# Decoder layer: the biases of cross attention are added on VectorE and GpSimd instead of by matmuls

## Chip, cores, metric

One core of one Trainium2 chip runs the whole program in one launch. The metric is device time in microseconds, the median of three runs for the kernel before. All arithmetic is fp32 but for two small routing matmuls in bf16.

## The reference

`x` is 64 sequences of 64 tokens by 256 features, 4096 rows in all; `ctx_2048` has the same shape. One decoder layer, each part on a layer norm of `x` and added to `x`:

```
x = x + attn(layernorm(x))                     # linear attention, 16 heads, feature maps, causal
x = x + xattn(layernorm(x), ctx_2048)
x = x + ffn(layernorm(x))                      # RMS norm, mixture of 32 experts, top 4, and a shared expert

def xattn(q, c):                               # q, c: rows x 256
    Q = (q @ Wq.T + bq).reshape(rows, 16, 16)  # 16 heads of 16, for each row
    K = (c @ Wk.T + bk).reshape(rows, 16, 16)
    V = (c @ Wv.T + bv).reshape(rows, 16, 16)
    score = Q @ K.T                            # 16 x 16 per row: head against head
    attn = softmax(score) @ V
    return attn.reshape(rows, 256) @ Wo.T + bo
```

The four bias vectors have 256 elements each and are not zero.

## The kernel before

The 4096 rows are 32 tiles of 128 rows. The first part of the program takes the tiles through a software pipeline (`pipeline`, `step`): in step n the stages A0, A1, A2, B, T1, T2, C1, C2 work on the tiles n-0 to n-7. A0 to A2 are the self attention, B and T1, T2 the cross attention, C1 and C2 the shared expert and the choice of experts. There are 39 steps: steps 0 to 9 are written out, steps 10 to 31 are a hardware loop of 11 turns with two steps each, steps 32 to 38 are written out again. After it the experts are run over gathered rows, and the results are gathered per token; the change touches none of that.

Every engine has its own `step` function, which issues that engine's instructions in a fixed order written by hand, and engines wait for each other by semaphores (`st.wait(name, lag)`). So an instruction that waits holds up all that stand behind it in the step function of its engine. PSUM banks are shared by hand as well: `TA` holds the value projection of self attention and then key and value of cross attention; `S[:, 1]` the transposed attention output and then Q; `S[:, 2]` the output projection; `KK` the scores.

What the change touches, in the order of a step:

- TensorE: `bias(bank, b)` is a matmul of the identity with a bias row broadcast to 128 partitions (`b_x`), which starts an accumulation (L505). `project` follows with two matmuls that add to it (L509). It stands in three places: ahead of the output projection W_o (stage C1, L541), ahead of key and value (stage A2, L604, 512 columns), ahead of Q (stage B, L616). Each fp32 matmul shows as two instructions. The bias of the output projection is issued before TensorE waits for `attT_ok`.
- ScalarE: at the start of its step it copies key and value out of `TA` into the padded buffers `k_p` and `v_p` (L756 and the helper's L731, signal `kv_cp`). Behind the norm of the next tile (`xn`) and ahead of the exponential of the scores (L818) it copies Q out of `S[:, 1]` into `q_p` (L731, signal `Q_cp`). Behind that stand the copies `hT` and `xT`.
- VectorE: its step begins with the transposes and the statistics `st_b`, `mv_b` of stage B (ScalarE makes `x1n` of them, and TensorE transposes it first thing in the cross attention of the step). Later come the residual sum of C1 (L999), the statistics of A0 (`st_a`, `mv_a`, L1077, L1080), then routing values of C2, then maximum and subtraction of the scores of T1 (L1094, L1097, signal `scm_ok`), and last the top 8 of C1 (L1103), which wait for the gate projection and ScalarE's `eg`.
- GpSimd: sends the token numbers to lists in DRAM by indirect DMA (L1272), two before and two after the sum `resid + y` of C1 (L1285).
- `resid` holds the rows of all tiles, between the stages too.

Of the kernel before, what the change touches and what calls it, by code (L numbers as in the profile page):

```python
# [24 lines left out]
ALU = mybir.AluOpType  # L25
# [5 lines left out]
D = 256  # L31
H = 16
DK = D // H
KC = D // P
# [11 lines left out]
def decoder_layer_kernel(nc, a, out):  # L46
# [24 lines left out]
    with ExitStack() as ctx:  # L71
# [6 lines left out]
        def sem(name):  # L78
# [3 lines left out]
        ident = sb("ident", [P, P])  # L82
# [18 lines left out]
        W_q = sb("W_q", [P, KC, D])  # L101
        W_o = sb("W_o", [P, KC, D])
        b_x = sb("b_x", [P, 4, D])
# [8 lines left out]
        lent = w2[:].rearrange("p e d -> p (e d)")  # L112
# [3 lines left out]
        prod = lent[:, 4096:8192].rearrange("p (n c) -> p n c", n=4)  # L116
# [23 lines left out]
        x1T = sb("x1T", [P, KC, P])  # L140
        c_t = sb("c_t", [P, 2, KC, P])
        q_p = prod[:, 0, :].rearrange("p (b h i) -> p b h i", b=2, h=H)
        k_p = prod[:, 1, :].rearrange("p (b h i) -> p b h i", b=2, h=H)
        v_p = prod[:, 2, :].rearrange("p (b h i) -> p b h i", b=2, h=H)
        q_t = prod[:, 3, 0:512].rearrange("p (c h t) -> p c h t", h=H, t=2)
        k_t = prod[:, 3, 512:1024].rearrange("p (c h t) -> p c h t", h=H, t=2)
        v_t = sb("v_t", [P, NP, H, 2])
# [8 lines left out]
        attT = sb("attT", [P, KC, P])  # L156
# [91 lines left out]
        TA = ps("TA", [P, 512])  # L248
# [3 lines left out]
        S = ps("S", [P, 4, 512])  # L252
# [3 lines left out]
        names = """w_in fold_in pad_in experts_in c_setup c_bd fold_ps fold_done setup_done  # L256
            st_a_ok mv_a_ok ln_a_ok r_a_ok nb_a_ok xn_ok xT_ps xT_ok q_ps k_ps v_ps tq_ok tk_ok v_ok qf_ok kp_ok kf_ok s_ps s_ok
            o_ps osq_ok ms_ps ln_o_ok r_o_ok oT_ok wo_ps x1_ok
            st_b_ok mv_b_ok ln_b_ok r_b_ok nb_b_ok x1n_ok x1T_ps x1T_ok kv_ps kv_cp Q_ps Q_cp
            par_ok qt_ok kt_ok vt_ok vs_ok sc_ps mx_ok scm_ok pr_ok prt_ok av_ps ao_ok pri_ok att_ok  # L260
            attT_ps attT_ok Wo_ps x2_ok st_c_ok mv_c_ok ln_c_ok r_c_ok y_ok v2_ok ln_2_ok r2_ok h_ok res_ok
            hT_ps hT_ok gu_ps eg_ok lne_ok sig_ok gs_ok act_ok top_ok topi_ok dl_ok ew_ok rs_ok
# [5 lines left out]
        s = {n: sem(n) for n in names}  # L268
# [56 lines left out]
        A0, A1, A2, B, T1, T2, C1, C2 = range(8)  # L325
# [4 lines left out]
        def row(st, lag):  # L330

            return resid[:, st.slot(lag), :].rearrange("p o d -> p (o d)")
# [23 lines left out]
        def token_tiles(eng, step):  # L356

            for q in range(4):
                step(Step(eng, 0, q, 4))
            with eng.Fori(1, NT // 4) as turn:  # L360
                for q in range(4):
                    step(Step(eng, turn, q, 4))

        def gate(eng, tick):

# [113 lines left out]
        def _(pe):  # L479
            mm = nc.tensor.matmul  # L480
# [4 lines left out]
            for n in range(4):  # L485
                if n >= 2:
                    pe.wait_ge(s["fold_done"], n - 1)
                bank = S[:, n % 2, :].rearrange("p (k d) -> p k d", k=KC)
                for k in range(KC):
                    for c in range(KC):  # L490
                        last = mm(bank[:, k, c * P:(c + 1) * P], w_nat[:, n // 2, c, k * P:(k + 1) * P],
                                  f_bd[:, n, :], start=True, stop=True)
# [7 lines left out]
                    last = nc.tensor.transpose(bank[:, k * P:(k + 1) * P], src[:, k * P:(k + 1) * P], ident[:])  # L500
                last.then_inc(s[done], 1)

            def bias(bank, b):

                mm(bank, ident[:], b, start=True, stop=False)  # L505

            def project(bank, lhs, w, done, biased=False):
                for k in range(KC):
                    last = mm(bank, lhs[:, k, :], w[:, k], start=(k == 0 and not biased), stop=(k == KC - 1))  # L509
                last.then_inc(s[done], 1)  # L510

            def step(st):
                if st.on(A1):
                    st.wait("xT_ok", A1)
                    for n, bank, done in ((0, QQ, "q_ps"), (2, KK, "k_ps")):
# [3 lines left out]
                        for f in range(2):  # L519
                            for c in range(KC):  # L520
                                for k in range(KC):
                                    last = mm(bank[:, (f * KC + c) * P:(f * KC + c + 1) * P],  # L522
                                              w_f[:, n + f, k, c * P:(c + 1) * P], xT[:, k, :],
                                              start=(k == 0), stop=(k == KC - 1))
# [13 lines left out]
                    flip(TB, x1n, "x1T_ps")  # L538
                if st.on(C1):
                    st.wait("s_ok", A2)  # L540
                    bias(S[:, 2, 0:D], b_x[:, 3, :])  # L541
                    st.wait("attT_ok", C1)
                    project(S[:, 2, 0:D], attT, W_o, "Wo_ps", biased=True)
                if st.on(A2):
                    st.wait("oT_ok", A2)
                    project(S[:, 3, 0:D], oT, w_o, "wo_ps")
# [10 lines left out]
                if st.on(T2):  # L557
# [6 lines left out]
                    for c in range(NP):  # L564
                        for j in range(4):
                            r = slice(PADW * j, PADW * (j + 1))
                            last = mm(QQ[r, c * PADW:(c + 1) * PADW], v_s[r, st.par(T2), c, :], pr_t[r, c, :],  # L567
                                      start=True, stop=True)
# [32 lines left out]
                if st.on(A2):  # L601
                    st.wait("kv_cp", B)
                    st.wait("v_ok", A1)
                    bias(TA[:], b_x[:, 1:3, :].rearrange("p n d -> p (n d)"))  # L604
                    pe.wait_ge(c_in[st.par(A2)], st.dma(A2))
                    project(TA[:], c_t[:, st.par(A2)], lent[:, 2048:3072].rearrange("p (k d) -> p k d", k=KC), "kv_ps", biased=True)
                if st.on(C1):
                    st.wait("h_ok", C1)
                    st.wait("acc_ok", C2)
# [3 lines left out]
                if st.on(B):  # L613
                    st.wait("attT_ok", C1)
                    st.wait("s_ok", A1)
                    bias(S[:, 1, 0:D], b_x[:, 0, :])  # L616
                    st.wait("x1T_ok", B)
                    project(S[:, 1, 0:D], x1T, W_q, "Q_ps", biased=True)
                if st.on(A0):
                    st.wait("xn_ok", A0)  # L620
                    st.wait("qf_ok", A1)
# [99 lines left out]
        def _(act):  # L721
# [8 lines left out]
            def copy(dst_, src, done):  # L730
                nc.scalar.copy(dst_, src).then_inc(s[done], 1)  # L731
# [14 lines left out]
            def tiles(bank):  # L746
                return bank.rearrange("p (k t) -> p k t", t=P)

            def kv_heads(bank):
                return bank.rearrange("p (h d) -> p h d", h=H)  # L750

            def step(st):
                if st.on(B):
                    st.wait("kv_ps", B)
                    st.wait("kt_ok", B + 2)
                    nc.scalar.copy(k_p[:, st.par(B), :, 0:DK], kv_heads(TA[:, 0:D]))  # L756
                    st.wait("vt_ok", B + 2)
                    copy(v_p[:, st.par(B), :, 0:DK], kv_heads(TA[:, D:2 * D]), "kv_cp")
                if st.on(B):
                    st.wait("mv_b_ok", B)  # L760
                    A_(r_b[:, 2:3], mv_b[:, 0:1], ACT.Identity, scale=-1.0)
# [44 lines left out]
                if st.on(A0):  # L806
# [1 line left out]
                    A_(r_a[:, 2:3], mv_a[:, 0:1], ACT.Identity, scale=-1.0)  # L808
                    rsqrt((r_a[:, 0:1], r_a[:, 1:2]), mv_a[:, 1:2], eps[:, 0:1], 1.0, st, "ln_a_ok", "r_a_ok", A0)
                    normal(xn, x_t[:, st.par(A0), :], mv_a, r_a, st, "a", A0)  # L810
                if st.on(B):
                    st.wait("Q_ps", B)
                    st.wait("qt_ok", B + 2)
                    copy(q_p[:, st.par(B), :, 0:DK], kv_heads(S[:, 1, 0:D]), "Q_cp")
                if st.on(T1):
                    st.wait("scm_ok", T1)
                    st.wait("prt_ok", T1 + 1)
# [67 lines left out]
        def _(v):  # L885
            tt = nc.vector.tensor_tensor
# [50 lines left out]
            v.wait_ge(s["w_in"], 16 * 11)  # L937

            def step(st):
                if st.on(T2):  # L940

                    st.wait("pr_ok", T2)
                    st.wait("av_ps", T2 + 1)
                    nc.vector.transpose(pr_t[:].rearrange("p c i -> p (c i)"), pr.rearrange("p c i -> p (c i)")
                                        ).then_inc(s["prt_ok"], 1)
# [50 lines left out]
                if st.on(C1):  # L996

                    st.wait("Wo_ps", C1)
                    tt(row(st, C1), row(st, C1), S[:, 2, 0:D], ALU.add).then_inc(s["x2_ok"], 1)  # L999
                    st.wait("x2_ok", C1)  # L1000
                    gate(v, s["tick"])
                    nc.vector.bn_stats(st_c[:], row(st, C1)).then_inc(s["st_c_ok"], 1)
# [71 lines left out]
                if st.on(A0):  # L1074
                    v.wait_ge(x_in[st.par(A0)], st.dma(A0))
                    gate(v, s["tick"])
                    nc.vector.bn_stats(st_a[:], x_t[:, st.par(A0), :]).then_inc(s["st_a_ok"], 1)  # L1077
                    st.wait("st_a_ok", A0)
                    gate(v, s["tick"])
                    nc.vector.bn_aggr(mv_a[:], st_a[:]).then_inc(s["mv_a_ok"], 1)  # L1080
                if st.on(C2):
                    st.wait("gap_ok", C2)
                    tt(over[:], rt(1), gap[:], ALU.mult).then_inc(s["gapo_ok"], 1)
                    if st.on(C2 + 2):
                        v.wait_ge(sent[st.par(C2)], st.dma(C2 + 2) * TOPK)
                        gate(v, s["tick"])
                    nc.vector.tensor_copy(tid[:, st.par(C2), :], number[:, bass.ds(st.tile(C2), 1), :].rearrange("p o k -> p (o k)"))
                    st.wait("gapo_ok", C2)
                    tt(slot[:, st.par(C2), :], dst_row[:], over[:], ALU.add).then_inc(s["slot_ok"], 1)  # L1089
# [131 lines left out]
        def _(g):  # L1221
# [47 lines left out]
            def enter(st, ks):  # L1269

                for k in ks:
                    gp.indirect_dma_start(  # L1272
                        out=list_d, out_offset=bass.IndirectOffsetOnAxis(ap=slot[:, st.par(C3), k:k + 1], axis=0),
                        in_=tid[:, st.par(C3), k:k + 1], in_offset=None).then_inc(sent[st.par(C3)], 16)

            def step(st):
                if st.on(C3):

                    st.wait("slot_ok", C3)
                    gate(g, s["tick"])  # L1280
                    enter(st, range(2))
                if st.on(C1):

                    st.wait("y_ok", C1)
                    tt(row(st, C1), row(st, C1), y[:], ALU.add).then_inc(s["res_ok"], 1)  # L1285
                if st.on(C3):
                    enter(st, range(2, TOPK))

            pipeline(g, step)
            last = Step(g, STEPS // 2, STEPS % 2)  # L1290
# [111 lines left out]
```

## Time and profile before

| | us |
|---|---|
| median of 3 runs | 1246.92 (1239.51 to 1248.34) |
| the profiled execution | 1248.49 |
| its span, first to last instruction | 1246.9 |

| engine | busy us | share of the span |
|---|---|---|
| TensorE, matmuls (PE) | 987.0 | 79% |
| TensorE, weight loads (PEld) | 745.3 | 60% |
| VectorE (DVE) | 653.4 | 52% |
| ScalarE (ACT) | 539.9 | 43% |
| GpSimd (POOL) | 469.0 | 38% |

The mean granted clock of TensorE is 0.92 of full speed. The pipeline of 39 steps takes the first 735 us or so of the span. Shares over the span mix it with the experts' part, so the pipeline is read in a timeline of one step and in the waits of its loop. Lines are those of the kernel printed above; L731 is the copy helper of ScalarE, L500 the transposes and L509 the projections of TensorE, which are told apart by their tiles ("w" stands for tiles that lie in the second expert weight's space: `q_p`, `k_p`, `v_p`, `sm`, the weights of key and value).

### The profile page before, as it was taken

The page shows a single profiled execution, that of the slowest core. Times are in us where ns is not written, and L with a number is a line of the kernel's source. Part 1 is how long each engine was busy: PE and PEld are TensorE (multiplying, and loading weights), DVE is VectorE, ACT ScalarE, POOL GpSimd, SP SyncE. Part 2 cuts the span into 40 slices and gives each one's busy share as a digit, 9 for nine tenths or more (in the row PEclk, how much of TensorE's full clock was granted, in tenths as well). Part 3 has the DMA queues.
Part 4 walks back from the last instruction along what each step waited for, and adds up shares of the span by engine and source line. Part 5 has one row for each costly group of instructions (what it writes and reads, how often), then busy time and mean ns, then how long its engine had stood idle before and what let it go on. Part 6 is the DMA issues. An engine that isn't in the chain of part 4 may idle for free.

```text
span 1246.9 us, 40779 instructions
## 1 busy us (share of the span) xinstructions
PE 987.0 (79%) x14427; PEld 745.3 (60%) x14428; DVE 653.4 (52%) x2008; ACT 539.9 (43%) x2057; POOL 469.0 (38%) x517
## 2 busy tenths in 40 slices
PE   4798889899999999999986646888778878887400
PEld 4666777678778787787865535555545555555200
DVE  1245675678787787777856642222222222222398
ACT  2454545556556556565543213433333434343200
POOL 2000021122221222212222244777777777777400
PEclk9789999899999999999988757999999999999855
DMA  6122200000000000000000142333333333333498
GB/s 199 48 81 62 78 20 24 14 25 17 21 17 21 25 17 21 20 18 25 17 15 6 45 114 62 103 104 102 101 96 101 104 102 101 101 103 101 140 324 275
DMA packets 63834, 92.70 MB, mean 74 GB/s; under 512 B 12832, under 2 KB 49312, under 8 KB 63776
## 3 DMA queue, kind: packets, MB, share of 16 engines
q1 hardware_dynamic: 44320, 49.86, 12.6%
q0 software_dynamic: 19456, 42.04, 11.1%
q8 instruction: 41, 0.67, 0.2%
q14 instruction: 17, 0.14, 0.0%
HBM read 62.29 MB, written 29.56 MB: 74 GB/s over the span
## 4 chain that ended last, share of the span: by engine, by line
PE 55%; issue 15%; DMA 10%; POOL 7%; DVE 7%; ACT 5%; POOLq 1%; DVEq 0%; ACTq 0%; SPq 0%
DMA soft<-h_rows,gcol 9%; PE TA L509 7%; PE S L509 7%; PE QQ L522 5%; PE KK L522 5%; PE KK L598 4%; PE TA L505 3%; PE TB L639 3%; POOL soft L1318 3%; PE S L584 3%; POOL results L1326 3%; PE QQ L567 3%; DVE w L1214 3%; PE S L505 2%; PE TB L500 2%
## 5 line engine op out<-in xcount | busy, mean ns | idle before, releaser
L1285 POOL TENSOR_TENSOR resid<-resid,y 128x256 f32 (+1 forms) x32 | 23.1, 722 | 474.8 <-DVE y L1021 474.8
L1318 POOL DMA_INDIRECT soft<-h_rows,gcol x160 | 155.4, 971 | 66.2 <-issue 61.3
L1326 POOL DMA_INDIRECT results<-v_s,dcol x160 | 156.8, 980 | 54.8 <-issue 31.5
L1272 POOL DMA_INDIRECT token_lists<-tid,slot x128 | 124.0, 969 | 108.2 <-DVE slot L1089 81.1
L713 PE MATMUL S<-w,v_t 128*128 x320 | 108.2, 420 | 0.3 <-DVE v_s L1176 0.3
L1176 DVE COPY v_s<-S 128x256 f32<-128x256 f32 x160 | 67.9, 425 | 74.4 <-PE S L713 69.4
L694 PE MATMUL QQ<-w,kblk 128*128 x320 | 88.6, 400 | 0.0
L694 PE MATMUL KK<-w,kblk 128*128 x320 | 88.3, 399 | 0.0
L1169 DVE TENSOR_TENSOR ao<-KK,ao 128x128 f32<-128x128 f32 x80 | 23.3, 292 | 115.4 <-ACT ao L867 115.4
L1169 DVE TENSOR_TENSOR ao<-QQ,ao 128x128 f32<-128x128 f32 x80 | 23.3, 292 | 112.6 <-ACT ao L867 112.6
L1103 DVE MAX8 top<-TB 128x8 f32<-128x32 f32 x32 | 6.4, 200 | 143.1 <-ACT eg L831 143.1
L598 PE MATMUL KK<-w 32*32 32x32 f32 x4096 | 55.8, 197 | 20.6 <-issue 17.6
L509 PE MATMUL TA<-w,c_t 128*128 128x512 f32 x128 | 70.1, 676 | 0.0
L708 PE MATMUL S<-ident,ao 128*128 128x128 f32 x160 | 46.6, 292 | 27.5 <-DVE ao L1169 27.0
L808 ACT ACTIVATE r_a<-mv_a 128x1 f32<-128x1 f32 x32 | 6.5, 203 | 140.1 <-DVE mv_a L1080 140.1
L522 PEld LDWEIGHTS QQ<-xT,w 128*128 128x128 f32 x512 | 65.2, 200 | 2.4 <-ACT xT L731 0.7
L731 ACT COPY kblk<-TA 128x256 f32<-128x256 f32 x80 | 29.8, 372 | 84.5 <-PE TA L500 84.5
L522 PE MATMUL QQ<-xT,w 128*128 128x128 f32 x512 | 65.5, 283 | 0.5 <-ACT xT L731 0.5
L598 PEld LDWEIGHTS KK<-w 32*32 32x32 f32 x4096 | 46.5, 107 | 28.3 <-issue 26.0
L500 PE MATMUL TA<-ident,soft 128*128 128x128 f32 x160 | 34.5, 298 | 36.0 <-DMA soft<-h_rows,gcol 35.5
L522 PE MATMUL KK<-xT,w 128*128 128x128 f32 x512 | 62.6, 275 | 0.0
L731 ACT COPY kblk<-TB 128x256 f32<-128x256 f32 x80 | 29.8, 373 | 74.6 <-PE TB L500 74.6
(230 smaller groups left out, 2386.6 us busy)
## 6 DMA issues: line engine op xcount, KB each, us to landing
w<-results SPq DMA_DIRECT2D x32, 512.0 KB, 4.7
w<-in_w SPq DMA_DIRECT2D x9, 1024.0 KB, 6.3
x_t<-in_x SPq DMA_DIRECT2D x32, 128.0 KB, 2.0
c_t<-in_ctxT SPq DMA_DIRECT2D x32, 128.0 KB
h_rows<-hrow SPq DMA_DIRECT2D x32, 128.0 KB, 2.4
out<-soft SPq DMA_DIRECT2D x32, 128.0 KB, 3.5
soft<-h_rows,gcol POOLq DMA_INDIRECT x160, 2.8
results<-v_s,dcol POOLq DMA_INDIRECT x160, 2.4
```

What stands on the lines that cost most here:

```text
L500: last = nc.tensor.transpose(bank[:, k * P:(k + 1) * P], src[:, k * P:(k + 1) * P], ident[:])
L505: mm(bank, ident[:], b, start=True, stop=False)
L509: last = mm(bank, lhs[:, k, :], w[:, k], start=(k == 0 and not biased), stop=(k == KC - 1))
L522: last = mm(bank[:, (f * KC + c) * P:(f * KC + c + 1) * P], w_f[:, n + f, k, c * P:(c + 1) * P], xT[:, k, :], start=(k == 0), stop=(k == K ...
L598: last = mm(KK[r, c * PADW:(c + 1) * PADW], q_t[r, c].rearrange("p h t -> p (h t)"), k_t[r, c].rearrange("p h t -> p (h t)"), start=True, ...
L694: last = mm(bank[:, 0:D], xgT[:, st.par(1), k, :], w13[:, bass.ds(e, 1), k, :].rearrange("p o f -> p (o f)"), start=(k == 0), stop=(k == K ...
L713: mm(S[:, 2 + st.par(3), 0:D], agT[:, st.par(3), :], w2[:, bass.ds(e, 1), :].rearrange("p o d -> p (o d)"), start=True, stop=True).then_in ...
L731: nc.scalar.copy(dst_, src).then_inc(s[done], 1)
L1176: nc.vector.tensor_copy(eo[:, st.par(3, 4), :], S[:, 2 + st.par(3), 0:D]).then_inc(s["eo_ok"], 1)
L1272: gp.indirect_dma_start(out=list_d, out_offset=bass.IndirectOffsetOnAxis(ap=slot[:, st.par(C3), k:k + 1], axis=0), in_=tid[:, st.par(C3), ...
L1318: gp.indirect_dma_start(out=xg[:, st.par(0, 4), :], out_offset=None, in_=h_d, in_offset=bass.IndirectOffsetOnAxis(ap=gcol[:, st.par(0, 4): ...
L1326: gp.indirect_dma_start(out=results_d, out_offset=bass.IndirectOffsetOnAxis(ap=dcol[:, st.par(SCATTER, 8):st.par(SCATTER, 8) + 1], axis=0) ...
```

## The change

The three bias matmuls and the helper `bias` go. ScalarE's three copies out of PSUM go. VectorE takes both over with two additions: key and value in one, at the very start of its step, and Q behind the statistics of A0, where it waits for `Q_ps`. GpSimd adds the output bias to the residual row of the tile in stage B, at the end of its step and after `x1n_ok`, in place; VectorE's residual sum in C1, three steps later, waits for that (`x1b_ok`).

```diff
@@ (set-up)
+        kv_p = prod[:, 1:3, :].rearrange("p n (b h i) -> p n b h i", b=2, h=H)
+        def heads(flat):
+            return flat.rearrange("p (h d) -> p h d", h=H)
@@ TensorE
-            def bias(bank, b):
-                mm(bank, ident[:], b, start=True, stop=False)
-            def project(bank, lhs, w, done, biased=False):
+            def project(bank, lhs, w, done):
                 for k in range(KC):
-                    last = mm(bank, lhs[:, k, :], w[:, k], start=(k == 0 and not biased), stop=(k == KC - 1))
+                    last = mm(bank, lhs[:, k, :], w[:, k], start=(k == 0), stop=(k == KC - 1))
@@ TensorE, C1, A2, B
-                    bias(S[:, 2, 0:D], b_x[:, 3, :])
...
-                    bias(TA[:], b_x[:, 1:3, :].rearrange("p n d -> p (n d)"))
...
-                    bias(S[:, 1, 0:D], b_x[:, 0, :])
@@ ScalarE, start of the step
-                if st.on(B):
-                    st.wait("kv_ps", B)
-                    st.wait("kt_ok", B + 2)
-                    nc.scalar.copy(k_p[:, st.par(B), :, 0:DK], kv_heads(TA[:, 0:D]))
-                    st.wait("vt_ok", B + 2)
-                    copy(v_p[:, st.par(B), :, 0:DK], kv_heads(TA[:, D:2 * D]), "kv_cp")
@@ ScalarE, behind xn, ahead of the exponential
-                if st.on(B):
-                    st.wait("Q_ps", B)
-                    st.wait("qt_ok", B + 2)
-                    copy(q_p[:, st.par(B), :, 0:DK], kv_heads(S[:, 1, 0:D]), "Q_cp")
@@ VectorE, start of the step
+                if st.on(B):
+                    st.wait("kv_ps", B)
+                    st.wait("kt_ok", B + 2)
+                    st.wait("vt_ok", B + 2)
+                    tt(kv_p[:, :, st.par(B), :, 0:DK], TA[:].rearrange("p (n h d) -> p n h d", n=2, h=H),
+                       b_x[:, 1:3, :].rearrange("p n (h d) -> p n h d", h=H), ALU.add).then_inc(s["kv_cp"], 1)
@@ VectorE, C1
                     st.wait("Wo_ps", C1)
+                    st.wait("x1b_ok", C1)
@@ VectorE, behind mv_a
+                if st.on(B):
+                    st.wait("Q_ps", B)
+                    st.wait("qt_ok", B + 2)
+                    tt(q_p[:, st.par(B), :, 0:DK], heads(S[:, 1, 0:D]), heads(b_x[:, 0, :]), ALU.add).then_inc(s["Q_cp"], 1)
@@ GpSimd, end of the step
+                if st.on(B):
+                    st.wait("x1n_ok", B)
+                    tt(row(st, B), row(st, B), b_x[:, 3, :], ALU.add).then_inc(s["x1b_ok"], 1)
```

## Rows read from the trace of the kernel before

**Rows 1.** Stretches of the loop and behind it; columns stand in the first line.

```profile
core 0: us, PE busy (x) PEld busy (x) DVE busy (x) ACT busy (x) POOL busy (x), PEclk, DMA share, GB/s
266.00:640.00 374.00, 360.34 (x7822) 299.57 (x7820) 281.87 (x908) 218.68 (x735) 88.06 (x97) 1.00 0.07 20
640.00:700.00 60.00, 42.34 (x1004) 31.25 (x1004) 34.35 (x116) 16.32 (x57) 12.86 (x14) 0.83 0.10 27
```

**Rows 2.** Chain of waits: start us, length us, what; first and last of 21 loop steps.

```profile
241.30 1.78 PE QQ L522 x16
...
630.08 1.78 PE QQ L522 x16
```

**Rows 3.** Waits from 280 to 590 us: total us, times, longest.

```profile
DVE top L1103 <- ACT eg L831: 58.6, 16, 3.7
ACT w L731 <- PE S L509: 9.5, 16, 0.6
```

**Rows 4.** Timeline of a loop step: start us, us, engine, line, instruction.

```profile
303.19 0.60 ACT L744 ACTIVATE x1n<-resid,r_b 128x256 f32 x1
...
304.72 0.84 PEld L509 LDWEIGHTS S<-W_o,attT 128*128 128x128 f32 x4
...
306.11 0.42 DVE L999 TENSOR_TENSOR resid<-resid,S 128x256 f32 x1 [0.45 <-PE S L509]
...
311.50 1.12 PE L505 MATMUL TA<-b_x,ident 128*128 128x512 f32 x2
...
312.46 1.88 PE L509 MATMUL TA<-w,c_t 128*128 128x512 f32 x4
...
313.47 0.18 DVE L1080 BATCH_NORM_AGGREGATE mv_a<-st_a 128x2 f32<-128x6 f32 x1 [0.15 <-DVE st_a L1077]
...
314.39 0.60 PE L505 MATMUL S<-b_x,ident 128*128 128x256 f32 x2
...
314.67 0.60 ACT L744 ACTIVATE xn<-x_t,r_a 128x256 f32<-128x256 f32 x1
314.68 0.69 DVE L1097 TENSOR_TENSOR soft<-KK,mx 128x512 f32<-128x512 f32 x1
314.83 1.03 PE L509 MATMUL S<-W_q,x1T 128*128 128x256 f32 x4
...
315.89 0.37 ACT L731 COPY w<-S 128x256 f32<-128x256 f32 x1 [0.62 <-PE S L509]
...
316.16 0.63 ACT L818 ACTIVATE soft<-soft 128x512 f32<-128x512 f32 x1
...
317.11 1.16 PE L639 MATMUL TB<-hT,w_sgu 128*128 128x128 f32 x8 [0.45 <-ACT hT L731]
...
319.09 0.20 DVE L1103 MAX8 top<-TB 128x8 f32<-128x32 f32 x1 [3.72 <-ACT eg L831]
```

**Rows 5.** The same timeline, from VectorE's first results of the next step.

```profile
321.65 0.14 DVE L958 BATCH_NORM_AGGREGATE mv_b<-st_b 128x2 f32<-128x6 f32 x1
...
322.91 0.60 ACT L744 ACTIVATE x1n<-resid,r_b 128x256 f32 x1
...
323.77 0.36 ACT L731 COPY attT<-S 128x256 f32<-128x256 f32 x1
...
324.21 0.84 PEld L509 LDWEIGHTS S<-W_o,attT 128*128 128x128 f32 x4
```

**Rows 6.** The same timeline where GpSimd adds, and VectorE's mask product.

```profile
308.86 0.72 POOL L1285 TENSOR_TENSOR resid<-resid,y 128x256 f32 x1 [11.11 <-DVE y L1021]
...
309.11 0.50 DVE L1029 TENSOR_TENSOR seen<-seen,mask_h 128x32 bf16<-128x32 bf16 x1
...
311.76 1.22 DVE L1072 TENSOR_TENSOR w<-S,causal 128x1024 f32<-128x1024 f32 x1
```

**Rows 7.** Short stretches; the columns are those of Rows 1.

```profile
229.00:230.00 1.00, 0.00 (x0) 0.00 (x0) 0.46 (x4) 0.65 (x4) 0.00 (x0) 0.69 0.00 0
670.00:672.00 2.00, 0.75 (x5) 0.34 (x4) 0.00 (x0) 1.16 (x3) 0.96 (x1) 1.00 0.02 1
```

**Rows 8.** Timeline of TensorE in step 35, where the clock is at 0.5.

```profile
705.79 2.07 PE L639 MATMUL TB<-hT,w_sgu 128*128 128x128 f32 x8 [2.45 <-ACT hT L731]
```

More of the change, by code:

```diff
@@ L258, in decoder_layer_kernel @@
             o_ps osq_ok ms_ps ln_o_ok r_o_ok oT_ok wo_ps x1_ok
-            st_b_ok mv_b_ok ln_b_ok r_b_ok nb_b_ok x1n_ok x1T_ps x1T_ok kv_ps kv_cp Q_ps Q_cp
+            st_b_ok mv_b_ok ln_b_ok r_b_ok nb_b_ok x1n_ok x1T_ps x1T_ok kv_ps kv_cp x1b_ok Q_ps Q_cp
             par_ok qt_ok kt_ok vt_ok vs_ok sc_ps mx_ok scm_ok pr_ok prt_ok av_ps ao_ok pri_ok att_ok
@@ L540, in step @@
                     st.wait("s_ok", A2)
-                    bias(S[:, 2, 0:D], b_x[:, 3, :])
                     st.wait("attT_ok", C1)
-                    project(S[:, 2, 0:D], attT, W_o, "Wo_ps", biased=True)
+                    project(S[:, 2, 0:D], attT, W_o, "Wo_ps")
                 if st.on(A2):
@@ L603, in step @@
                     st.wait("v_ok", A1)
-                    bias(TA[:], b_x[:, 1:3, :].rearrange("p n d -> p (n d)"))
                     pe.wait_ge(c_in[st.par(A2)], st.dma(A2))
-                    project(TA[:], c_t[:, st.par(A2)], lent[:, 2048:3072].rearrange("p (k d) -> p k d", k=KC), "kv_ps", biased=True)
+                    project(TA[:], c_t[:, st.par(A2)], lent[:, 2048:3072].rearrange("p (k d) -> p k d", k=KC), "kv_ps")
                 if st.on(C1):
@@ L615, in step @@
                     st.wait("s_ok", A1)
-                    bias(S[:, 1, 0:D], b_x[:, 0, :])
                     st.wait("x1T_ok", B)
-                    project(S[:, 1, 0:D], x1T, W_q, "Q_ps", biased=True)
+                    project(S[:, 1, 0:D], x1T, W_q, "Q_ps")
                 if st.on(A0):
@@ L747, in tiles @@
                 return bank.rearrange("p (k t) -> p k t", t=P)
-            def kv_heads(bank):
-                return bank.rearrange("p (h d) -> p h d", h=H)
             def step(st):
-                if st.on(B):
-                    st.wait("kv_ps", B)
-                    st.wait("kt_ok", B + 2)
-                    nc.scalar.copy(k_p[:, st.par(B), :, 0:DK], kv_heads(TA[:, 0:D]))
-                    st.wait("vt_ok", B + 2)
-                    copy(v_p[:, st.par(B), :, 0:DK], kv_heads(TA[:, D:2 * D]), "kv_cp")
                 if st.on(B):
```

## Prediction

> **What bounds the kernel now.** I read the stretches first. In the loop TensorE's matmuls are busy 360.34 of 374.00 us and VectorE 281.87, at full clock [rows 1]; that looks like a kernel that TensorE binds. The chain of waits gives the pace: 20 steps from 241.30 to 630.08 us, 19.44 us a step [rows 2]. The waits then show that the engines are tied in a ring: once a step VectorE waits for ScalarE's `eg` ahead of the top 8, 58.6 us in 16 steps or 3.66 each, and ScalarE waits for the Q projection, 0.6 each [rows 3]. The timeline shows the ring, and I follow it from W, the weight load of the W_o projection at 304.72 [rows 4]:
>
> - TensorE from W to the end of the Q projection, 314.83 + 1.03 = 315.86: 11.14 us.
> - ScalarE copies Q at 315.89, then makes the exponential at 316.16, then `hT`; TensorE does the shared and gate projections at 317.11; VectorE's top 8 start at 319.09. From the end of Q to there: 3.23 us, of which 2.93 from the start of the exponential.
> - VectorE's work to the end of `mv_b`, 321.65 + 0.14 = 321.79: 2.70 us here. ScalarE's `x1n` ends at 323.51, 1.72 later, and W of the next step is 324.21, another 0.70 [rows 5]. In the step before, x1n ended at 303.79 and W came 0.93 later [rows 4].
>
> 11.14 + 3.23 + 2.70 + 1.72 + 0.70 = 19.49, the period. So TensorE sits on this ring for about 13 us, and VectorE and ScalarE for the rest. VectorE runs through from 306.11 to 315.37 almost without a stop, and what it does there is a second line beside TensorE's: it ends `mv_a` at 313.65, 8.93 after W, while Q is ready at 11.14. Now they are independent. The change ties them.
>
> The sum is made against the profiled execution, 1248.49 us with a span of 1246.9, and gives a difference; that execution lies 1.6 above the median of 1246.92, and I add the difference to the median. A change under about 1% cannot be told from none.
>
> **TensorE's part.** Three bias products of two matmuls each go. The key and value bias is worth the distance of its start to the projection's, 312.46 - 311.50 = 0.96; the Q bias 314.83 - 314.39 = 0.44 [rows 4]; both stand between W and the end of Q, so Q is ready 1.40 earlier after W, at 9.74. The W_o bias is issued while TensorE waits for `attT`, which ends 323.77 + 0.36 = 324.13, with W at 324.21 [rows 5]: it is hidden in that step. In the other one, W came 0.93 instead of 0.70 after x1n, so 0.23 is freed. Mean gain 0.12. Bounds 0 and 0.44, the price of a bias of that size; I stay with the observed 0.12.
>
> **Q on VectorE.** This is the costly edit. VectorE ends `mv_a` 8.93 after W and now stands still until 9.74 plus the hand-over, about 0.9 us. Queued behind the waiting addition are the routing values, the maximum and the subtraction of the scores; ScalarE's exponential waits for those, `hT` is copied behind it, TensorE's gate projection waits for `hT`, and the top 8 for that. The steps: hand-over from TensorE 0.03 to 0.15 (ScalarE starts 0.03 after the end of Q; I take 0.12); addition 0.42, as the sum with PSUM at L999; from there to the end of the subtraction as from `mv_a`'s end now, 315.37 - 313.65 = 1.72; hand-over to ScalarE, again 0.12; then 2.93 [rows 4]. Together 5.31 us from Q to the top 8, where it was 3.23: +2.08. Against 1.40 from TensorE: **+0.68**. ScalarE's freed copy was 0.27 of the 3.23, and is counted.
>
> **Key and value on VectorE.** 128x512 out of PSUM is 0.69 at L1097 [rows 4]. It stands ahead of all of stage B, between the top 8 and `mv_b`, on the ring; it cannot use the idle 3.7 us before the top 8, since it is queued behind them. Neighbouring instructions overlap by some hundredths, so 0.65, bounds 0.6 and 0.8 for its four-dimensional output. The two ScalarE copies it replaces ran before `mv_b` was there and gain nothing. TensorE's value projection needs the addition, but two microseconds later. **+0.65**.
>
> Per step 0.68 + 0.65 - 0.12 = **+1.2 us** (0.9 to 1.5 with the bounds).
>
> **The output bias on GpSimd.** 128x256 costs 0.72 there [rows 6]. Three steps lie between it and its reader, and GpSimd waits most of the step, so the wait at L999 costs nothing; the cover is that idle time, and without it 0.72 would come on each step. It can still block VectorE: beside the present GpSimd sum, which ends at 309.58, VectorE took 0.50 for 32 columns of `seen`, until 309.61 [rows 6]. The Trainium skill, SBUF — State Buffer, section "SBUF: two separate sides", has it that GpSimd and a VectorE instruction with two SBUF inputs exclude each other for the whole instruction; by that rule, the trace agrees. The new sum follows the fourth DMA issue, about 3.2 us behind the start of the old one, near 312.0, where VectorE runs the mask product, one input of which is in PSUM [rows 6]. I take 0; the bound is 0.72.
>
> **How many steps.** The loop has 22: 26.4 us. Steps 6 to 9 and 32 to 34 have the same ring: 7 more, 8.4 us. Steps 2 to 5 have no C1, so TensorE sets their pace and each saves 1.4: -5.6. Steps 35 to 37 have only the W_o bias, under the same wait: 0. Sum **+29 us**.
>
> **The clock.** TensorE now works through, at a granted clock of 1.00, its 2.4 GHz level [rows 1]. After the change it ends Q at W + 9.74 and begins the shared projection at W + 13.1 (the top 8 come at 9.74 + 5.31 = 15.05, and the projection begins 319.09 - 317.11 = 1.98 ahead of them); between lie only the transposition of `xn` (which ends ScalarE's work no earlier than now, 315.27, W + 10.55) and 32 narrow matmuls, about 1.0 us of work in 3.4, an estimate from the kernel's present step. The nearest rows point both ways: in the step from 229 to 230 it had nothing to do and the clock averaged 0.69, so it fell there to its lower level, 0.5 or 1.2 GHz; at 670 to 672, busy 0.75 of 2, it held [rows 7]. A fall would meet the shared and gate projections: the shared one takes 2.07 at 0.5 against 1.16 [rows 4, 8], with the gate's share of the same ratio 1.3 us more on the ring. Ends: 0 and 22 x 1.3 = 28 us. The gap lies nearer to the first row than to the second, but is not empty; I take two steps in five, 9 x 1.3 = **+12 us**.
>
> Total 29 + 12 = +41: **1288 us**.
>
> **Rivals.**
> - *TensorE binds after all, so the biases are pure gain.* For it: busy 96% in the loop. If only TensorE's own time counted, 22 steps x 1.84 (0.96 + 0.44 + 0.44) = 40 us less, and the kernel takes 1207. It decides if VectorE reaches Q only once Q is ready and its 1.1 us of additions fall into its idle 3.7. Against: by the timeline it is there 0.8 too early, and the idle time lies behind the order. The Trainium skill, Perfetto Trace Analysis, section "Identifying the Most-Contended Engine", judges TensorE by its weight loads and not by matmul busy time; by that rule TensorE has room and this rival loses. The weight loads are busy 299.57 of 374.00, or 80% [rows 1]. Chance 0.08.
> - *About even.* Hand-overs near 0, the W_o bias freed whole, the fill steps gaining more at their low clock, and no fall: per step 0.4 or less, 1247 to 1259. Chance 0.12.
> - *The clock falls in every step.* 29 + 28 and some from the written-out steps: 1305 to 1315. Chance 0.10.
> - *GpSimd's sum blocks VectorE each step.* 0.72 x 22 = 16 more: 1304. Chance 0.05.
> - *The forecast*, slower by the Q wait and the key and value addition: 1262 to 1304 by its bounds. Chance 0.65.
>
> **The numbers.** Predicted 1288. The range may leave out 2 in 10: 1250 to 1308 leaves out the faster case (0.08), a part of the even one (0.03) and the upper half of the clock's (0.07). Slower by over 1% (above 1259.4): 0.65 + 0.10 + 0.05 = 0.80; within 1%: 0.12; faster by over 1%: 0.08.
>
> **What would show it.** In the changed kernel: a step of 20.6 to 21 us in the chain; a new wait of VectorE for the Q projection of 0.8 to 1.0 a step; the wait before the top 8 down from 3.66 to about 3.0; Q ready 9.7 after W; TensorE waiting for `xn` and longer for `hT`; the clock in 266 to 640 between 0.93 and 1.00. If VectorE does not wait for Q, or a step takes under 19.4, the forecast is wrong at its main step. If `x1b_ok` is ever waited for, the GpSimd step is.

## The result, and the profile after

The changed kernel takes 1399.43 us (median of 4 runs, 1391.22 to 1403.11), the kernel before, run beside it, 1246.38 (4 runs, 1239.51 to 1248.34): a ratio of 1.1231 with a 95% interval of 1.1175 to 1.1287. The prediction was 1288 us, 1250 to 1308. The sign is right, and the loss is 153 us where 41 were forecast: the prediction is wrong, and the larger part of the loss has a cause that stands nowhere in it. The profiled execution took 1403.11 us, its span is 1401.5. Some executions of a kernel run at a lower granted clock and take 2 to 3% longer; the ratios and their intervals leave them out.

The stretches of the loop first; columns as in [rows 1].

```profile
266.00:640.00 374.00, 292.51 (x5582) 241.49 (x5572) 234.04 (x689) 152.79 (x491) 75.93 (x85) 0.82 0.06 18
640.00:700.00 60.00, 48.17 (x816) 40.49 (x817) 34.53 (x104) 24.64 (x79) 11.68 (x13) 0.76 0.06 16
```

Against [rows 1], in the same 374 us: 5582 matmuls instead of 7822, TensorE less busy (292.5 for 360.3), the clock at 0.82 instead of 1.00. No engine has become the bound. The top 8 of steps 10 and 30, from the timeline, give the pace:

```profile
217.50 0.20 DVE L1098 MAX8 top<-TB 128x8 f32<-128x32 f32 x1 [3.18 <-ACT eg L815]
...
753.22 0.20 DVE L1098 MAX8 top<-TB 128x8 f32<-128x32 f32 x1 [4.43 <-ACT eg L815]
```

Step 31 follows 24.0 later, at 777.2. So 21 steps take 559.7 us, 26.65 each. In the kernel before they take 414.7, 19.75 each with the first turn of the loop, which is slower than the others; the steady ones take 19.3 and 19.5 in turn. After the change they take 24 and 30.5 in turn. An addition that costs the same in every step does not make two equal steps differ by 6 us. The waits from 330 to 640 us, twelve steps (engine, tile, line, what it waited for; total, times, longest):

```profile
ACT soft L802 <- DVE soft L1092: 46.1, 12, 5.5
DVE w L1075 <- PE S L509: 40.3, 12, 5.0
DVE top L1098 <- ACT eg L815: 38.2, 11, 4.4
PE TB L636 <- ACT hT L728: 25.2, 11, 2.4
PEld QQ L522 <- issue: 19.5, 6, 3.6
PEld KK L597 <- issue: 18.7, 12, 2.1
```

VectorE's wait for Q (L1075, the promised new wait) is there, 3.4 a step instead of 0.8 to 1.0. The last two rows are the surprise: TensorE stands before L522 in every second step for 3.2 us, and before L597 in each for 1.6, and the releaser is "issue": no semaphore, no other engine. The timeline of one such step (start us, length us, engine, instruction, idle before):

```profile
397.29 0.68 PE L642 MATMUL S<-osq,headmask 128*128 128x256 f32 x2
400.67 3.14 PE L522 MATMUL QQ<-xT,w 128*128 128x128 f32 x16 [2.70 <-issue]
...
409.56 1.00 PE L566 MATMUL QQ<-pr_t,v_s 32*32 32x32 f32 x94
411.56 0.50 PE L566 MATMUL QQ<-pr_t,v_s 32*32 32x32 f32 x34 [0.99 <-issue]
...
413.07 0.81 PE L597 MATMUL KK<-w 32*32 32x32 f32 x59
415.39 1.18 PE L597 MATMUL KK<-w 32*32 32x32 f32 x69 [1.51 <-issue]
416.50 2.94 PE L509 MATMUL TA<-w,c_t 128*128 128x512 f32 x4
```

A run of 128 small matmuls that depend on nothing new is cut after 94, another after 59, and TensorE stands for a microsecond or more in the middle. Behind such a gap the clock has fallen: the granted clock is 1.00 up to 415 us and 0.50 from 416 to 418, and the context projection at 416.50 takes 2.94, where it took 1.88 in [rows 4]. What TensorE lacks there is instructions. The part of the profile's page on the DMA queues (packets, MB, share) shows it, of the whole span after:

```profile
q8 instruction: 130, 2.13, 0.7%
```

and of the kernel before:

```profile
q8 instruction: 41, 0.67, 0.2%
```

A packet is 16 KB. Queue q8 brings TensorE's program: the experiments below that lengthen nothing but that program move its count from 41 to 131, and leave that of the other instruction queue, q14, at 17. From 270 to 630 us it brings 61 packets after the change:

```profile
q8 instruction: 61, 1.00, 1.2%
```

and before the change that stretch has no row of q8 at all. In the kernel before no packet of q8 starts between 233 and 636 us. So there TensorE's loop stays on the engine from its second turn on, and in the changed one it is fetched anew in every turn, some 9 packets each (61 in 6.75 turns).

The second new thing stands at the end of VectorE's part:

```profile
413.98 1.16 DVE L1058 TENSOR_SCALAR route<-ew,rs 128x4 f32 x1
414.36 0.73 POOL L1285 TENSOR_TENSOR resid<-resid,b_x 128x256 f32 x1
415.05 1.21 DVE L1063 TENSOR_TENSOR w<-S,causal 128x1024 f32<-128x1024 f32 x1
```

GpSimd's new sum does not meet the mask product, as the prediction had it, but the instruction ahead of that: the scaling of four routing weights, 0.33 us before, takes 1.16 and ends when the sum ends.

**The theory of the first.** It takes a packet for 256 instructions of TensorE. By a count of the compiled programs, which no trace shows, the loop is instructions 5338 to 7002 of TensorE's program before and 5270 to 6912 after: the written-out steps ahead of it lost 68 instructions, which moved its start. With some 55 more that the loader puts in front (an estimate, from where the gaps fall in the written-out steps; by these counts all the shifts below agree with any number from 38 to 65) the loop before lies in seven packets' worth of program, and after, though 22 instructions shorter, it straddles an eighth. The theory: seven stay resident, eight do not. The Trainium skill, Runtime: NRT & Kernel Launch, section "Instruction fetch mechanics", has it that TensorE's instruction memory is 128 KiB, is refilled in blocks of 16 KiB (256 instructions), and that a taken branch whose target is not in the current window of two such blocks forces a fetch. Of the window this trace shows otherwise: a loop of 1664 instructions by the count, over six blocks long, is not fetched again, with no packet between 233 and 636 us, and the measurement decides. That seven blocks and one ahead just fill 128 KiB is an estimate from that section of the Trainium skill; no run here tells it from another reason for the same threshold. The section also calls the crossing of a block "mostly hidden"; in this trace it is not: the gaps shown are 0.99 to 2.70 us long, and the measurement decides.

### The profile page after: what moved, and what is told of

Read it like the earlier page. It is cut to its first block, busy times and chain, and to the rows that moved or that the text cites. A ratio compares the mean times of both kernels' runs of the same rounds, so it can differ in the third digit from the quotient of the medians.

```text
span 1401.5 us, 40506 instructions
## 1 busy us (share of the span) xinstructions
PE 1022.1 (73%) x14235; PEld 786.2 (56%) x14236; DVE 713.3 (51%) x2072; ACT 521.3 (37%) x1961; POOL 493.4 (35%) x549
## 4 chain that ended last, share of the span: by engine, by line
PE 49%; issue 18%; DVE 10%; DMA 9%; POOL 6%; ACT 5%; SPq 1%; DVEq 1%; POOLq 0%; ACTq 0%
PE TA L509 8%; DMA soft<-h_rows,gcol 7%; PE QQ L522 7%; PE S L509 6%; PE KK L597 4%; PE KK L522 4%; PE TB L636 3%; POOL soft L1316 3%; POOL results L1324 3%; PE QQ L566 3%; PE S L583 3%; DVE w L1209 2%; PE TB L504 2%; PE S L642 2%; DVE soft L1092 2%
## 5 line engine op out<-in xcount | busy, mean ns | idle before, releaser
L522 PE MATMUL QQ<-xT,w 128*128 128x128 f32 x512 | 99.6, 376 | 26.0 <-issue 25.6
L522 PEld LDWEIGHTS QQ<-xT,w 128*128 128x128 f32 x512 | 98.6, 290 | 35.2 <-issue 31.6
L636 PE MATMUL TB<-hT,w_sgu 128*128 128x128 f32 x256 | 47.7, 343 | 72.1 <-ACT hT L728 72.1
L509 PE MATMUL TA<-w,c_t 128*128 128x512 f32 x128 | 97.5, 905 | 0.0
L691 PE MATMUL QQ<-w,kblk 128*128 x320 | 94.8, 422 | 0.0
L597 PE MATMUL KK<-w 32*32 32x32 f32 x4096 | 61.2, 214 | 44.0 <-issue 43.5
L636 PEld LDWEIGHTS TB<-hT,w_sgu 128*128 128x128 f32 x256 | 40.3, 240 | 78.4 <-ACT hT L728 78.4
L597 PEld LDWEIGHTS KK<-w 32*32 32x32 f32 x4096 | 52.5, 125 | 50.7 <-issue 47.4
L802 ACT ACTIVATE soft<-soft 128x512 f32<-128x512 f32 x32 | 20.1, 629 | 140.0 <-DVE soft L1092 140.0
L1075 DVE TENSOR_TENSOR w<-S,b_x 128x256 f32<-128x256 f32 x32 | 13.6, 424 | 103.7 <-PE S L509 103.7
L522 PE MATMUL KK<-xT,w 128*128 128x128 f32 x512 | 65.2, 282 | 0.0
```

The source lines that it names most:

```text
L509: last = mm(bank, lhs[:, k, :], w[:, k], start=(k == 0), stop=(k == KC - 1))
L522: last = mm(bank[:, (f * KC + c) * P:(f * KC + c + 1) * P], w_f[:, n + f, k, c * P:(c + 1) * P], xT[:, k, :], start=(k == 0), stop=(k == K ...
L597: last = mm(KK[r, c * PADW:(c + 1) * PADW], q_t[r, c].rearrange("p h t -> p (h t)"), k_t[r, c].rearrange("p h t -> p (h t)"), start=True, ...
L636: mm(TB[:, f * P:(f + 1) * P], w_sgu[:, k, f, :], hT[:, k, :], start=(k == 0), stop=(k == KC - 1))
L691: last = mm(bank[:, 0:D], xgT[:, st.par(1), k, :], w13[:, bass.ds(e, 1), k, :].rearrange("p o f -> p (o f)"), start=(k == 0), stop=(k == K ...
```

## The experiments

The rival to the theory was plain: the additions, GpSimd's sum and the waits they bring are each dearer than priced, and the gaps are their consequence. Shifts are made of waits that are always fulfilled, put ahead of TensorE's first work; two of them compile to one instruction (by its trace the kernel shifted by 112 executes 40618 instructions, the unshifted one 40506):

```diff
+            for _ in range(2 * SHIFT):
+                pe.wait_ge(s["c_small"], 1)
             pe.wait_ge(s["fold_in"], 16 * 9)
```

**Shift the changed kernel by 112 instructions.** 

> The changed kernel with 112 instructions that do nothing (waits that are long satisfied) at the head of TensorE's program, nothing else. Theory 'reload': the loop of 1642 TensorE instructions of the changed kernel lies across one block of 16 KB of instructions too many and is fetched anew in every turn (130 instruction packets in the page against 41); moved by 112 instructions it lies in one block less, so the packets fall back to about 40, the step takes 20.5 to 21 us, and the kernel takes 1275 to 1295 us. Rival 'ring and clock alone' (the Q wait, the key and value addition and the fallen clock, only larger than forecast): the placement changes nothing, 1390 to 1405 us and 25 us a step or more.

Measured: 1313.97 us, ratio 1.0505 (1.0445 to 1.0566), 41 instruction packets, clock 0.97 from 270 to 640 us. More than half of the loss is gone by adding instructions that do nothing. Less is gone than expected, though, and the steps take 20.8 to 22.9 us, not 20.5 to 21: something besides the place costs more than forecast.

**Shift the kernel before by 128**, which puts its loop across an eighth block, **and by 56**, which doesn't. 

> The kernel before, with 128 such instructions at the head of TensorE's program. Theory 'reload': this placement puts the loop across one block too many, so about 90 more instruction packets appear, TensorE stands still several times a turn, and the time rises to 1330 to 1400 us without any change to the arithmetic. Rival: 1247 us within 1%.

> Control: the kernel before with 56 such instructions. Theory 'reload': the loop still lies in as few blocks as before, 1240 to 1255 us and about 41 packets. If the idle instructions themselves cost something, this one shows it (up to 4 us at the start).

Measured: by 128, 1372.34 us, ratio 1.0973 (1.0930 to 1.1016), 131 packets, loop steps of 21.8 and 29.4 in turn; by 56, 1259.14 us, ratio 1.0082 (1.0057 to 1.0106), 41 packets, loop steps of 19.3 and 19.5 as before. The kernel before, with nothing of the change in it, takes 10% longer for its place: of the 125.9 us by which the profiled execution's span is longer, 118.6 lie in the 21 steps of the loop. The shift by 56 costs 0.8%, more than was expected, and none of that in the loop: its profiled execution is 4.3 us late ahead of it (top 8 of step 10 at 219.6 instead of 215.3). From 270 to 640 us with the shift of 128; columns as in [rows 1]:

```profile
270.00:640.00 370.00, 315.17 (x5911) 253.00 (x5912) 215.14 (x689) 169.22 (x560) 65.18 (x72) 0.87 0.07 18
```

and its page:

```profile
q8 instruction: 131, 2.15, 0.8%
```

**Shift the changed kernel by 68**, so that its loop begins at instruction 5338 as in the kernel before, **and by 40**, which leaves it, by the count, 11 short of the block's end. 

> The changed kernel with 68 idle instructions at the head of TensorE's program, so that its loop begins at the same instruction, 5338, as in the kernel before. Theory 'reload': no fetch in the loop (41 packets), the same step as with 112 (21.0 to 21.5 us), and 1290 to 1312 us; it is the base for the parts below. Rival, that 112 was a lucky number and the block boundary not the cause: anything near 1399.

> The changed kernel with 40 instructions put ahead of TensorE's first work, so that its loop begins 40 instructions later than in the changed kernel; shifts by 68 and by 112 made it fast. Theory (the loop must lie in at most seven 16 KB pieces of TensorE's program): by the count of instructions the loop's first one still lies 11 short of the next piece's start, the loop touches eight pieces, and nothing is gained: 1385 to 1410 us, about 130 instruction packets, loop steps alternating near 24 and 30. Rival (any shift or delay of the start cures it, or it fades with the shift): 1305 to 1350 us.

Measured: by 68, 1311.05 us, ratio 1.0528 (1.0494 to 1.0563), 40 packets; by 40, 1389.57 us, ratio 1.1110 (1.1053 to 1.1167), 130 packets. A delay or a shift as such cures nothing; for the changed kernel the threshold lies between 40 and 68. The timeline of the one shifted by 40 has the gaps still, now at other instructions:

```profile
409.96 1.22 PE L524 MATMUL QQ<-xT,w 128*128 128x128 f32 x4 [3.10 <-issue]
412.96 2.72 PE L524 MATMUL QQ<-xT,w 128*128 128x128 f32 x12 [1.78 <-issue]
```

So the place costs 1399 - 1311 = 88 us of the 153 net of what the shift itself costs. In the loop alone it is more: the 21 steps take 559.8 us in the changed kernel and 454.3 in the one shifted by 68, 105.4 less, but the shifted one is 11.0 later ahead of the loop (top 8 of step 10 at 228.5 instead of 217.5). The kernel shifted by 68 is the one in which the change itself can be read, and all that follow have their loop at 5338 too, except late_adds.

**One part at a time**, each in the kernel before: Q's addition on VectorE; the key and value addition on VectorE; the output bias on GpSimd. Each is the part of the change's diff that has its name, and no other. 

> The kernel before, and of the change only Q's bias on VectorE at its place behind mv_a (25 idle instructions, loop at 5338). Theory 'Q wait': Q is ready 0.44 us earlier after the weight load of W_o, the way over VectorE to the top 8 costs 2.1 us more, so a step of 20.9 to 21.2 us and 1275 to 1292 us; VectorE waits 1.5 to 2 us a step for Q. Rival, that the rest of the loss after alignment is the clock or GpSimd: under 1258.

> The kernel before, and of the change only the key and value bias on VectorE at the start of its step (31 idle instructions, loop at 5338). Ring: TensorE 0.96 us less, of which 0.7 is usable before the scores bind, VectorE 0.65 more: a step of 19.3 to 19.6 us, 1240 to 1252 us. By the forecast's own price (plus 0.65 and nothing back) it would be 1258 to 1262.

> The kernel before, and of the change only the output bias on GpSimd (12 idle instructions, loop at 5338). Theory 'GpSimd blocks': VectorE's small product of ew and rs, 0.33 us before, takes 1.1 to 1.2 us beside the new sum; alone this meets slack (the scores wait for Q's copy anyway), a step of 19.3 to 19.7 us and 1243 to 1255 us. If the sum were free as forecast: that product stays 0.33 us, 1242 to 1248 us.

Measured: Q alone 1307.98 us, 1.0486 (1.0450 to 1.0522), above what was expected; key and value alone 1235.08, 0.9907 (0.9872 to 0.9943), a gain, and beyond what was expected; output bias alone 1244.50, 0.9983 (0.9964 to 1.0002). Q's addition alone loses nearly what the shifted kernel with all three loses. The profiled execution of Q alone has a span of 1334.4, 28 us over the median, and a mean clock of 0.89 in the loop, so only its steps at full clock are read. They take 20.8 and 21.0 us, 1.5 over those of before; for 22 steps that is 33 of the 61 us lost. Where the rest lies in the faster executions is open, as none of them was profiled. One of them:

```profile
404.38 1.88 PE L515 MATMUL TA<-w,c_t 128*128 128x512 f32 x4
...
406.32 1.03 PE L515 MATMUL S<-W_q,x1T 128*128 128x256 f32 x4
...
407.39 0.42 DVE L1085 TENSOR_TENSOR w<-S,b_x 128x256 f32<-128x256 f32 x1 [1.76 <-PE S L515]
...
409.44 0.63 ACT L819 ACTIVATE soft<-soft 128x512 f32<-128x512 f32 x1 [2.20 <-DVE soft L1102]
...
412.51 0.20 DVE L1108 MAX8 top<-TB 128x8 f32<-128x32 f32 x1 [3.10 <-ACT eg L832]
```

From the end of Q, 407.35, to the top 8: 5.16, where [rows 4] have 3.23 and the prediction had 5.31. The chain is the one it named: the maximum and the subtraction stand behind the waiting addition, the exponential behind those.

With the output bias alone, the hold of the routing product is whole (L1073, 1.152 us a time, 14 times), and the kernel as a whole loses nothing by it: the loop steps are 19.4 and 19.8 where they were 19.3 and 19.5. The bias matmul that TensorE no longer does is in this as well, and late_wo_pe below puts that at about 0.25 a step, so the hold may cost up to 0.4 here.

**Does the hold cost when Q is on VectorE?** The shifted change, with GpSimd's sum a step later, behind its first two sends:

```diff
                     enter(st, range(2))
+                if st.on(T1):
+                    st.wait("x1n_ok", T1)
+                    tt(row(st, T1), row(st, T1), b_x[:, 3, :], ALU.add).then_inc(s["x1b_ok"], 1)
...
-                if st.on(B):
-                    st.wait("x1n_ok", B)
-                    tt(row(st, B), row(st, B), b_x[:, 3, :], ALU.add).then_inc(s["x1b_ok"], 1)
```

> The changed kernel, aligned as in a_aligned (68 instructions ahead), with GpSimd's sum moved one step later, behind its first two sends, so that it no longer runs beside the scaling of the routing weights on VectorE. Theory A (the 0.83 us by which that product is held is absorbed, since VectorE stands 0.57 us for Q even behind it): the product is back at 0.33 us, the wait for Q grows to about 1.4, and the time stays within 0.5% of a_aligned, 1305 to 1316. Theory B (the hold is paid each step): 18 us less, 1290 to 1297.

Measured: 1296.90 us, 1.0393 (1.0352 to 1.0434) against 1.0528 (1.0494 to 1.0563) for the one shifted by 68: some 17 us less by the ratios, 14 by the medians. Theory A falls. The loop steps are 20.3 and 20.8 instead of 20.8 and 21.3 with some of 22, and the clock holds at 1.00. From its timeline:

```profile
408.18 0.32 DVE L1060 TENSOR_SCALAR route<-ew,rs 128x4 f32 x1
408.31 1.22 DVE L1065 TENSOR_TENSOR w<-S,causal 128x1024 f32<-128x1024 f32 x1
...
410.01 0.18 DVE L1073 BATCH_NORM_AGGREGATE mv_a<-st_a 128x2 f32<-128x6 f32 x1 [0.15 <-DVE st_a L1070]
...
411.14 0.42 DVE L1077 TENSOR_TENSOR w<-S,b_x 128x256 f32<-128x256 f32 x1 [0.94 <-PE S L511]
...
411.87 0.44 PE L506 MATMUL QQ<-ident,xn 128*128 128x128 f32 x2 [0.77 <-ACT xn L743]
```

In the one shifted by 68 the wait of L1077 is 0.57 and TensorE's for `xn` 1.13. By what way the hold gets through to the ring is open: what stands behind VectorE's wait for Q should be protected by it. TensorE's wait for `xn` shrinks without the hold, and its wait for `hT` grows, from 1.05 to 1.42.

**Both additions late.** If the order is what costs, they should be free in VectorE's wait for the top 8. They were moved behind the subtraction of the scores:

```diff
                       ).then_inc(s["scm_ok"], 1)
+                if st.on(A2):
+                    st.wait("kv_ps", A2)
...
+                       b_x[:, 1:3, :].rearrange("p n (h d) -> p n h d", h=H), ALU.add).then_inc(s["kv_cp"], 1)
+                if st.on(B):
+                    st.wait("Q_ps", B)
...
+                    tt(q_p[:, st.par(B), :, 0:DK], heads(S[:, 1, 0:D]), heads(b_x[:, 0, :]), ALU.add).then_inc(s["Q_cp"], 1)
```

late_adds is this in the change shifted by 112; late_moved has GpSimd's sum moved as well and a shift of 68; late_wo_pe has the output bias back on TensorE, nothing on GpSimd, and a shift of 56. 

> The changed kernel, moved by 112 instructions, with VectorE's two additions put behind the subtraction of the scores, ahead of the top 8, where VectorE is idle for 3.7 us a step (key and value then one step earlier, of the tile in stage A2). Theory 'ring': the wait for Q no longer holds the scores and the additions are in idle time, so the ring is 0.7 to 0.9 us a step shorter than before the change: 1222 to 1238 us. Rival 'clock' (TensorE now has too little work between Q and the gate projection): the clock falls in part of the steps and the gain is lost, 1240 to 1260 us.

> Both VectorE additions behind the scores' subtraction ahead of the top 8 as in late_adds, GpSimd's sum moved as in sum_moved, 68 instructions ahead. Theory (the place of the two additions in VectorE's order is what costs; late_adds still paid GpSimd's hold of 0.83 us and 112 instructions of delay): loop steps of 19.2 to 19.5 and 1228 to 1238 us. Rival (the hold was absorbed there too): as late_adds, 1237 to 1243.

> Both VectorE additions late as in late_adds, the output bias back on TensorE and nothing on GpSimd, 56 instructions ahead. Theory: the output bias is hidden on TensorE under the wait for attT or costs up to 0.23 us a step, so about as late_moved, up to 5 us more: 1230 to 1243 us. Rival (the bias on TensorE is on the ring whole, 0.44 a step): 1240 to 1250.

Measured: late_adds 1240.52 us, 0.9937 (0.9905 to 0.9969); late_moved 1226.08, 0.9803 (0.9766 to 0.9840); late_wo_pe 1225.75, 0.9821 (0.9788 to 0.9854). The same three additions, in another place of the same queues and with the loop in seven blocks, are about 2% faster than the kernel before instead of 12% slower. late_adds missed its forecast and landed in the range of the rival, that the clock would fall; but its clock is 1.00 in the loop. What it has and late_moved has not is the hold, 1.16 us in each of its loop steps read, and it takes 19.4 and 19.8 a step against 18.4 and 18.9: with the additions late, the hold costs about 0.9 a step. late_moved and late_wo_pe came out faster than their forecasts. The timeline of late_moved:

```profile
400.54 0.69 DVE L1084 TENSOR_TENSOR soft<-KK,mx 128x512 f32<-128x512 f32 x1
401.15 0.68 DVE L1090 TENSOR_TENSOR w<-TA,b_x 128x512 f32<-128x512 f32 x1
401.74 0.41 DVE L1095 TENSOR_TENSOR w<-S,b_x 128x256 f32<-128x256 f32 x1
...
404.42 0.20 DVE L1100 MAX8 top<-TB 128x8 f32<-128x32 f32 x1 [2.26 <-ACT eg L817]
```

No wait stands before either addition, and the wait for the top 8 has shrunk from 3.7 to 2.26. The steps take 18.4 and 18.9, 0.8 less than before the change: of the 1.40 that TensorE gives back between W and the end of Q more than half is kept, and part goes into its wait for `xn`, 0.75 there. Leaving the output bias on TensorE costs about 0.25 a step in the loop (18.7 and 19.1). The whole run shows nothing of it because late_wo_pe, whose shift is another, is 11.4 us earlier ahead of the loop (top 8 of step 10 at 201.1 instead of 212.5).

## Why the prediction was wrong, point by point

- **The missing step: where the loop lies.** The prediction counts what each removed product takes and never asks what removing instructions does to the place of those that follow: its sum has TensorE's part as a gain alone, and nothing for the place, without a reason. It is worth 88 us of the 153 net of the shift that undoes it, 105.4 in the 21 steps of the loop, and 125 in the kernel before with a shift of 128 (1372 against 1247). No rival had it. The trace of the kernel before could have been asked: it has no instruction packet between 233 and 636 us. "The clock falls in every step" (1305 to 1315) had the symptom, through idle time before the shared projection; the falls in the changed kernel come behind the gaps instead.
- **Q on VectorE, +2.08 less what TensorE gives back.** The mechanism holds, and the size nearly: 5.16 measured from Q to the top 8 against 5.31. For Q alone the prediction's terms give 2.08 - 0.44 = 1.64 a step; measured 1.5, at full clock. The wait was to be 0.8 to 1.0; it is 0.94 in the kernel with the sum moved, 0.57 with it in place, and 3.4 in the changed kernel, where TensorE is late by its gaps.
- **Key and value on VectorE, +0.65.** With its 0.96 on TensorE that is -0.31 for the part alone; the loop steps fell by only 0.1 (19.0 and 19.7), and 13 us were won ahead of the loop (top 8 of step 10 at 202.0 instead of 215.3). The order of the terms was right, the size in the loop was not, and TensorE's weight loads wait there up to 0.8 a step for `xn`.
- **The output bias, TensorE's part 0.12.** Too small: late_wo_pe against late_moved gives about 0.25 a step, within the bounds of 0 and 0.44.
- **The step, 20.6.** With all three edits, no gaps and no hold it is 20.3 and 20.8, mean 20.5: +1.1 over the 19.4 of before, where +1.2 was forecast. With the hold it is 21.1 at full clock. The sum came out for the ring, with Q a little under and key and value a little over.
- **GpSimd's sum, 0 with a bound of 0.72.** This step failed. The cover named, GpSimd's idle time, was real; the partner was wrong. The sum met the instruction ahead of the mask product, and the hold is worth 14 to 17 us. The rival "GpSimd's sum blocks VectorE each step" (1304) had its mechanism and its size, at a chance of 0.05. The prediction leaned on the Trainium skill, SBUF — State Buffer, section "SBUF: two separate sides", for a lock against VectorE instructions with two SBUF inputs. The traces show that a product of a 128x4 tile with one column is held as well (1.16 us for 0.33; from 243 to 600 us in 12 of the 13 times that the changed kernel's trace has it, and in all 83 of the five other kernels with the sum in that place), and freed when the sum is moved. The prediction let the sum begin near 312.0, and the routing product ended at 311.96 in that step of the trace: an instruction 0.04 us from a forecast start should have been priced.
- **Steps outside the loop, +8.4 and -5.6.** In the changed kernel the first steps gain more than forecast: the transposition of `xn` of step 3 begins at 64.3 instead of 67.8, and that of step 6 at 113.6 instead of 122.4, -8.8 where -5.6 was forecast. From there to the top 8 of step 10 the kernel loses 11.0, where four steps at 1.2 were forecast, and from step 31 to the last top 8 another 6.2, where three were. So "TensorE sets their pace" holds for steps 2 to 5. In the shifted kernels it does not hold for steps 4 and 5: the one with the sum moved gains up to step 3 (62.7) and is at 130.8 in step 6. Its waits from 75 to 135 us:

```profile
ACT soft L804 <- DVE soft L1094: 21.4, 3, 7.4
DVE w L1077 <- PE S L511: 20.9, 3, 7.2
...
PEld KK L599 <- issue: 6.7, 3, 2.5
```

  That much of it comes with the shift, and not with the change, is seen in the kernel before with its shift of 56, which is at 65.6 in step 3 and at 128.6 in step 6, and where ScalarE's copy of Q waits as long:

```profile
ACT w L733 <- PE S L511: 17.3, 3, 6.6
```

- **The clock, +12.** Not in this form. In the kernel with the sum moved it is 1.00 through the loop, with TensorE waiting 0.77 for `xn` and 1.4 for `hT` in each step; in the one shifted by 68 it is 0.98, and has steps of 22 among those of 21. It falls where the fetch gaps stand: 0.82. For the idle time that the prediction weighed, its lower bound of 0 is the right value in the kernel with the sum moved. With Q alone moved the profiled execution, a long one, does have falls in its loop without a fetch there (0.89, steps of about 24), so 0 is not shown for every order of these instructions.

Taken together, by the spans of the profiled executions: the changed kernel is 154.6 us longer than the one before, 2.2 of them up to the top 8 of step 10, 145.1 in the 21 steps of the loop, 6.2 from there to the last top 8 and 1.2 behind it. Of the 145.1 in the loop the place is 105.4, GpSimd's hold, with the falls of the clock that went with it, 18.4 (454.3 in the one shifted by 68, 436.0 with the sum moved), and the 21.3 that are left are the ring that the prediction priced.

## What to carry to other kernels

Ahead of pricing an edit of a loop, look at the instruction queue's row in the loop's stretch: if it is empty, the loop stays on the engine, and an edit anywhere ahead of it or in it can end that; a shift by a few dozen empty instructions is the first experiment to make. Such a shift also moves the code ahead of the loop, which cost 11 us here, so compare the stretches and not the whole time alone. An operation moved to an engine that is idle part of the time costs nothing only if it stands in the queue where that idle time is; here the place is the difference between 1297 and 1226 us. For a sum on GpSimd, look at every small VectorE instruction within a microsecond of its forecast start, not at the one it should meet.

## What was not expected of the hardware

- TensorE's loop of 1642 to 1664 instructions (by the count of the compiled programs) is fetched once or again in every turn, by its place alone: 40 or 41 packets of 16 KB against 130 or 131, steps of 19.3 and 19.5 us against 21.8 and 29.4, in programs that do the same. Where it is fetched again, a turn of the changed kernel's loop takes about 9 packets.
- A fetch gap (1.0 to 3.6 us in the loop of the changed kernel) carries a second cost: the clock falls behind it (the context projection 2.94 us for 1.88).
- A `TENSOR_SCALAR` of 128x4 on VectorE that begins 0.4 us ahead of a GpSimd sum is held to the sum's end, 1.16 us for 0.33.
